# Rewriting the ending of a gated cross-attention and feed-forward kernel, where no next group fills the engines

### What is the reference?

```python
# x (8, 1024, 512) f32, ctx (8, 64, 256); 16 heads of 32; Wo, Wq 512x512; ternary weight 512x512
def block(x, ctx):
    xn = layernorm(x)
    q, k, v = xn @ Wq + bq, ctx @ Wk + bk, ctx @ Wv + bv          # split into 16 heads
    attn = softmax(q @ k.T / sqrt(32))                            # 64 keys
    x = x + tanh(g_xattn) * (concat_heads(attn @ v) @ Wo + bo)
    s = max(act_scale, 1e-5)
    xq = clip(round(layernorm(x) / s), -127, 127) * s
    return x + tanh(g_ffn) * (xq @ (ternary_weight - 1).T + bias)
```

### Which lines change?

The ending alone is rewritten; the loop stays as it is. The four row maxima of G1 come sooner on VectorE; output projections of G0 are cut in two halves that stand between the scores. On ScalarE the four pairs of exponentials of G1 run in a row, and deviations and scaled norms of G0 follow them. The y of G0 and its feed-forward results are put into the score banks, and the feed-forward of G1's tiles 2 and 3 into the `ps_tr` banks. The second norm's last steps, clip, transposing DMA and store of G1 work in parts of two, one and one tiles (`LAST_PARTS`) where they worked in two parts of two. GpSimd adds the biases between these steps in a new order.

```diff
@@ -64,6 +64,7 @@
 
 G0, G1 = G - 2, G - 1
 B1 = G1 // GPB
+LAST_PARTS = ((0, 2), (2, 3), (3, 4))
 
 
 def has(g):
@@ -209,7 +210,20 @@
         y_rounded, yqT_ready = sem("y_rounded"), [sem("yqT_ready0"), sem("yqT_ready1")]
         x1_biased, ffn_done, out_ready = sem("x1_biased"), sem("ffn_done"), sem("out_ready")
 
+        yqT_last = sem("yqT_last")
+
         block = ctx.enter_context(nc.Block())
+
+        def score_bank(t):
+            return ps_score[:, t // 2, t % 2 * 512:(t % 2 + 1) * 512]
+
+        def y_bank(g, t):
+            return score_bank(t) if g == G0 else ps_tr[:, 1 - t % 2, :]
+
+        def ffn_bank(g, t):
+            if g == G0:
+                return score_bank(t)
+            return y_bank(g, t) if g == G1 and t >= 2 else ps_proj[:, t % 2, :]
 
         def kv_bank(n):
@@ -309,17 +323,19 @@
             sp.dma_start(res[:, 1, :, :], x_g[G1]).then_inc(res_loaded[1], 16)
             transpose_yq(G0, 0)
             transpose_yq(G0, 1)
-            for n in range(2):
-                sp.wait_ge(ffn_done, T * G0 + 2 * n + 2)
-                transpose_yq(G1, n)
+            for n, (first, last) in enumerate(LAST_PARTS):
+                sp.wait_ge(ffn_done, T * G0 + last)
+                sp.wait_ge(yq_ready, 2 * G1 + n + 1)
+                sp.dma_start(yqT[:, first:last, :, :].rearrange("p t c n -> p (t c) n"),
+                             yq[:, first:last, :].rearrange("p t d -> p (t d)"),
+                             transpose=True).then_inc((*yqT_ready, yqT_last)[n], 16)
             sp.wait_ge(out_ready, T * (G0 + 1))
             sp.dma_start(out_g[G0], res[:, 0, :, :]).then_inc(out_stored[0], 16)
-            for n in range(2):
-                sp.wait_ge(out_ready, T * G1 + 2 * n + 2)
-                sp.dma_start(out_g[G1][:, 2 * n:2 * n + 2, :],
-                             res[:, 1, 2 * n:2 * n + 2, :]).then_inc(out_stored[1], 16)
...
...
-            def project_out(g, s, t):
+            def project_out(g, s, t, ks=range(C)):
                 if t >= 2:
                     pe.wait_ge(x1_ready, T * g + t - 1)
 
                 pe.wait_ge(attT_ready, T * g + t + 1)
                 ts = slice(t * P, (t + 1) * P)
-                for k in range(C):
+                for k in ks:
                     last = split_mm(ps_proj[:, t % 2, :],
                                     ((attT_hi[:, k, ts], wo_hi[:, k, :]), (attT_hi[:, k, ts], wo_lo[:, k, :]),
                                      (attT_lo[:, k, ts], wo_hi[:, k, :])), k == 0, k == C - 1)
-                last.then_inc(wo_done, 1)
+                if ks[-1] == C - 1:
+                    last.then_inc(wo_done, 1)
 
             def feed_forward(g, s, t):
-                if t >= 2:
+                if g == G0 or g == G1 and t >= 2:
+                    pe.wait_ge(y_rounded, T * g + t + 1)
+                elif g == G1:
+                    pe.wait_ge(x1_ready, T * g + t + 3)
+                elif t >= 2:
                     pe.wait_ge(out_ready, T * g + t - 1)
-                elif has(s + 1):
+                else:
                     pe.wait_ge(qT_ready, C * (s + 1) + t + 3)
+                if g == G1 and t == T - 1:
+                    pe.wait_ge(yqT_last, 16)
                 else:
-                    pe.wait_ge(x1_ready, T * g + t + 3)
-                pe.wait_ge(yqT_ready[t // 2], 16 * (g + 1))
+                    pe.wait_ge(yqT_ready[t // 2], 16 * (g + 1))
                 for k in range(C):
-                    last = pe.matmul(ps_proj[:, t % 2, :], yqT[:, t, k, :], wt_T[:, k, :],
+                    last = pe.matmul(ffn_bank(g, t), yqT[:, t, k, :], wt_T[:, k, :],
                                      start=k == 0, stop=k == C - 1)
                 last.then_inc(ffn_done, 1)
 
@@ -563,33 +587,32 @@
             score_for_max(G1, B1, 1, 1)
             transpose_att(G0, 2)
             transpose_att(G0, 3)
-            project_out(G0, G1, 0)
+            project_out(G0, G1, 0, range(0, 2))
             score_for_max(G1, B1, 1, 2)
             score_for_max(G1, B1, 1, 3)
-            project_out(G0, G1, 1)
+            project_out(G0, G1, 0, range(2, C))
             transpose_max(G1)
-            project_out(G0, G1, 2)
+            project_out(G0, G1, 1, range(0, 2))
             score(G1, B1, 1, 0)
             score(G1, B1, 1, 1)
+            project_out(G0, G1, 1, range(2, C))
+            score(G1, B1, 1, 2)
+            project_out(G0, G1, 2, range(0, 2))
+            score(G1, B1, 1, 3)
+            project_out(G0, G1, 2, range(2, C))
             project_out(G0, G1, 3)
-            score(G1, B1, 1, 2)
-            score(G1, B1, 1, 3)
             for t in range(T):
                 apply_v(G1, B1, 1, t)
                 if t >= 2:
                     transpose_att(G1, t - 2)
-            for t in range(T):
+            project_out(G1, G, 0)
+            transpose_att(G1, 2)
+            transpose_att(G1, 3)
+            for t in range(1, T):
                 project_out(G1, G, t)
-                if t == 0:
-                    transpose_att(G1, 2)
-                    transpose_att(G1, 3)
-            for t in range(T):
-                if t < 2:
-                    pe.wait_ge(x1_ready, T * G1 + t + 3)
+            for t in range(T):
                 feed_forward(G0, G, t)
             for t in range(T):
-                if t < 2:
-                    pe.wait_ge(out_ready, T * G0 + t + 3)
                 feed_forward(G1, G, t)
 
 
@@ -643,13 +666,15 @@
 
             def scaled_norm2(g, slot, t):
                 act.wait_ge(ln2_done, T * g + t + 1)
-                if t >= 2:
+                if g == G0:
+                    act.wait_ge(att_ready, T * G1 + t // 2 + 3)
+                elif t >= 2:
                     act.wait_ge(y_rounded, T * g + t - 1)
                 elif t == 1 and has(g + 1):
                     act.wait_ge(maxT_ready, g + 2)
                 else:
                     act.wait_ge(attT_ready, T * (g + 1))
-                nc.scalar.activation(ps_tr[:, 1 - t % 2, :], res[:, slot, t, :], ACT.Identity, scale=a2[:, t:t + 1],
+                nc.scalar.activation(y_bank(g, t), res[:, slot, t, :], ACT.Identity, scale=a2[:, t:t + 1],
                                      bias=nb2[:, t:t + 1]).then_inc(y_ready, 1)
 
             def high_attT(s, t):
@@ -750,26 +775,23 @@
 
             high_attT(G0, 2)
             high_attT(G0, 3)
-            deviation2(G0, 0, 0)
-            deviation2(G0, 0, 1)
             max_rows(G1)
+            for c in range(C):
+                probabilities(G1, c)
+            for t in range(T):
+                deviation2(G0, 0, t)
+            for t in range(2):
+                high_attT(G1, t)
             scaled_norm2(G0, 0, 0)
             scaled_norm2(G0, 0, 1)
-            probabilities(G1, 0)
-            deviation2(G0, 0, 2)
-            probabilities(G1, 1)
-            probabilities(G1, 2)
-            deviation2(G0, 0, 3)
-            probabilities(G1, 3)
+            for t in range(2, T):
+                high_attT(G1, t)
             scaled_norm2(G0, 0, 2)
             scaled_norm2(G0, 0, 3)
-            for t in range(T):
-                high_attT(G1, t)
-            deviation2(G1, 1, 0)
-            deviation2(G1, 1, 1)
+            for t in range(3):
+                deviation2(G1, 1, t)
             scaled_norm2(G1, 1, 0)
             scaled_norm2(G1, 1, 1)
-            deviation2(G1, 1, 2)
             deviation2(G1, 1, 3)
             scaled_norm2(G1, 1, 2)
             scaled_norm2(G1, 1, 3)
...
@@ -1018,46 +1040,66 @@
                 add_attention(g, slot, t)
                 mean2(g, t)
 
+            def variance2_last(n):
+                first, last = LAST_PARTS[n]
+                dve.wait_ge(sq2_done, T * G1 + last)
+                V.tensor_scalar(ve2[:, first:last], sq2[:, first:last], 1.0 / D, EPS,
+                                ALU.mult, ALU.add).then_inc(ve2_done, 1)
+
+            def shift2_last(n):
+                first, last = LAST_PARTS[n]
+                dve.wait_ge(rstd2_done, 2 * G1 + n + 1)
+                V.tensor_scalar(a2[:, first:last], rstd2[:, first:last], consts[:, 2:3], None,
+                                ALU.mult).then_inc(a2_done, 1)
+                dve.wait_ge(a2_done, 2 * G1 + n + 1)
+                for t in range(first, last):
+                    V.tensor_scalar(nb2[:, t:t + 1], nmean2[:, t:t + 1], a2[:, t:t + 1], None,
+                                    ALU.mult).then_inc(ln2_done, 1)
+
             row_max(G1, 0)
+            row_max(G1, 1)
             low_attT(G0, 2)
-            row_max(G1, 1)
-            low_attT(G0, 3)
-            attention_of(G0, 0, 0)
             row_max(G1, 2)
             row_max(G1, 3)
-            attention_of(G0, 0, 1)
+            low_attT(G0, 3)
+            for t in range(T - 1):
+                attention_of(G0, 0, t)
+            low_p_last(G1)
+            attention_of(G0, 0, T - 1)
             variance2(G0, 0)
-            attention_of(G0, 0, 2)
```

(116 more changed lines are left out.)

### What did one profiled run look like?

The page is one execution under the profiler, slowest core; times in us unless marked ns, Lnnn a source line. Parts: engine busy times, 40 slices in busy tenths (PEclk is TensorE's granted clock), DMA queues, the critical chain, the costliest instruction groups (busy, mean ns, idle before and its releaser), DMA issues.

```text
span 646.3 us, 12391 instructions
## 1 busy us (share of the span) xinstructions
PE 586.2 (91%) x4727; PEld 293.9 (45%) x4756; DVE 484.7 (75%) x1026; ACT 397.5 (62%) x614; POOL 416.7 (64%) x343
## 2 busy tenths in 40 slices
PE   2769899999999999999999999999999999998494
PEld 1333545444454545444454545444454545454341
DVE  5997678878687878778687878778687866757464
ACT  3846775666858475666858475666858474553640
POOL 4644749395776849396676849496675848182663
PEclk9889999999999999999999999999999999999798
DMA  8958132917355362916355362917356252313104
GB/s 303 289 131 228 42 61 58 245 33 229 66 200 87 121 157 58 245 35 227 66 198 89 126 154 53 249 33 229 65 199 89 87 127 66 108 33 131 26 8 162
DMA packets 128314, 82.60 MB, mean 128 GB/s; under 512 B 119040, under 2 KB 119552, under 8 KB 122368
## 3 DMA queue, kind: packets, MB, share of 16 engines
q1 hardware_dynamic: 128256, 81.81, 47.8%
HBM read 38.80 MB, written 16.78 MB: 86 GB/s over the span
## 4 chain that ended last, share of the span: by engine, by line
PE 30%; DVE 27%; ACT 25%; issue 10%; POOL 5%; DMA 2%; SPq 1%; DVEq 0%; ACTq 0%; POOLq 0%
PE ps_proj L330 21%; ACT p L634 9%; ACT pT_hi L636 7%; DVE res L861 5%; ACT qT_hi L618 4%; DVE res L830 4%; DVE nmax L823 3%; PE ps_tr L422 3%; DVE pT_lo L806 3%; POOL res L1103 3%; PE ps_score L363 2%; ACT ps_tr L652 2%; DVE qT_lo L818 2%; DVE attT_lo L877 2%; ACT y L641 2%
## 5 line engine op out<-in xcount | busy, mean ns | idle before, releaser
L330 PE MATMUL ps_proj<-xnT,wq_hi 128*128 128x512 f16 x512 | 154.9, 385 | 3.3 <-DMA xnT<-xn_hilo 3.3
L1092 POOL TENSOR_TENSOR pT_lo<-p,pT_hi 128x1024 f16<-128x1024 f32 x48 | 101.6, 2129 | 51.3 <-ACT pT_hi L636 51.3
L599 ACT ACTIVATE attT_hi<-ps_tr 128x512 f16<-128x512 f32 x64 | 38.1, 598 | 131.5 <-PE ps_tr L422 131.5
L1081 POOL TENSOR_TENSOR xn_hilo<-xn,xn_hilo 128x512 f16<-128x512 f32 x64 | 76.0, 1197 | 49.5 <-ACT xn_hilo L599 49.5
L330 PE MATMUL ps_proj<-wo_hi,attT_hi 128*128 128x512 f16 x256 | 97.5, 381 | 5.0 <-DVE attT_lo L877 5.0
L330 PE MATMUL ps_proj<-xnT,wq_lo 128*128 128x512 f16 x256 | 98.0, 383 | 0.0
L330 PE MATMUL ps_proj<-wo_lo,attT_hi 128*128 128x512 f16 x256 | 97.0, 379 | 0.0
L330 PE MATMUL ps_proj<-wo_hi,attT_lo 128*128 128x512 f16 x256 | 97.0, 379 | 0.0
L818 DVE SCALAR_TENSOR_TENSOR qT_lo<-ps_proj,bqk,qT_hi 128x512 f16<-128x512 f32 x64 | 47.9, 749 | 54.0 <-ACT qT_hi L618 54.0
L1103 POOL TENSOR_TENSOR res<-res,bias_b 128x512 f32<-128x512 f32 x64 | 79.3, 1272 | 10.8 <-DVE pT_lo L806 10.8
L1077 POOL TENSOR_TENSOR rstd<-ve,half 128x2 f32<-128x2 f32 x32 | 22.5, 702 | 91.2 <-DVE ve L841 91.2
(11 more groups left out here) (105 smaller groups left out, 1182.2 us busy)
## 6 DMA issues: line engine op xcount, KB each, us to landing
res<-in_x SPq DMA_DIRECT2D x16, 1024.0 KB, 5.8
x_in<-in_x SPq DMA_DIRECT2D x15, 1024.0 KB, 7.0
out_x<-res SPq DMA_DIRECT2D x15, 1024.0 KB, 4.8
x_in<-in_x SPq DMA_DIRECT2D x2, 512.0 KB, 4.7
y<-in_L_xattn_Wq SPq DMA_DIRECT2D x1, 1024.0 KB, 8.2
pT_hi<-in_L_ffn_ternary_weight SPq DMA_DIRECT2D x1, 1024.0 KB, 5.9
att<-in_L_xattn_Wo SPq DMA_DIRECT2D x1, 1024.0 KB, 7.8
out_x<-res SPq DMA_DIRECT2D x2, 512.0 KB, 3.3
```

Source lines behind the costliest of these rows:

```text
L330: last = pe.matmul(dst, lhsT, rhs, start=k0 and n == 0, stop=k1 and n == len(pairs) - 1)
L1081: gp.tensor_tensor(xn_hilo[:, t, 1, :], xn[:, t % 2, :], xn_hilo[:, t, 0, :], ALU.subtract).then_inc(xn_split, 1)
L1092: gp.tensor_tensor(pT_lo[:, 2 * c:2 * c + 2, :].rearrange("p a n -> p (a n)"), p32[:, c % 2, :], pT_hi[:, 2 * c:2 * c + 2, :].rearrange("p ...
```

### How fast was the old version?

| what | before |
|---|---|
| median of 3 runs | 649.42 us |
| the profiled execution, its time | 648.07 us |
| its span in the profile | 646.3 us |
| TensorE busy in the span | 586.2 us (91%) |
| VectorE / ScalarE / GpSimd busy | 484.7 (75%) / 397.5 (62%) / 416.7 us (64%) |
| TensorE busy in 600 to 610 us | 2.06 of 10 us, mean granted clock 0.85 |
| TensorE busy in 630 to 640 us | 5.31 of 10 us, mean granted clock 0.83 |

### What was expected?

The prediction took a chain through the last group's attention, not an engine's throughput, to bound the kernel. Its terms, 8 - 3 + 6 = 11 us of gain, went with a forecast of 638.8 us, between 635.0 and 643.5.

### What happened to the run time?

Faster: a run takes 1.7% less time than it did.

The changed kernel takes 638.71 us (median of 4 runs, 636.8 to 639.16) against 649.33 us of the kernel before in the same comparison: a ratio of 0.983, 95% interval 0.981 to 0.985, 10.6 us less. The profiled execution has a span of 637.4 us; TensorE is busy for 588.9 us of it (92%).

What follows compares the result with a forecast made beforehand.

Steps and rivals of the forecast that it cites:

- The first term: Last group's attention: without deviations and clip in the chain, value products start near 602, some 8 us earlier.
- the second: After the value products start: four postponed deviations, norms and roundings share VectorE, ScalarE and GpSimd, costing perhaps 3 us.
- the third: Kernel's end: last transposing DMA freed from the feed-forward; it, clip and store move one tile, about 6 us back.
- The first exponential: ScalarE, last group: with only half a projection before the scores it runs near 592.5, 5.3 us earlier.
- GpSimd's three subtractions: From first exponential to first value product: about 9.4 us instead of 12.0, limited by these, 2.1 us each.
- The wait named in it: At the end: the last transposing DMA (3.04 us, from 637.18) no longer waits for feed-forward, now in score banks.
- the smaller parts of the last norms: At the end: DMA, clip and store move one tile instead of two, counted within about 6 us back.
- The way to the other side: Postponed norms put the last group's divisions and norms back by over 11 us, small DMAs queue: 652 us; slower, chance 0.04.

### Why was the prediction right?

The time (638.8 us said, 638.71 us measured) is right, closer than its sum: the three terms add up to 11 us, the rows show 9.7 us. The first term is right within a microsecond, the second about right in size, the third too large; a gain of the clock, which the prediction put at nothing, made up for part of what the third lacks. That the time was hit within 0.1 us is luck.

**The main cause.** The ending was bound by the last group's attention: TensorE stood idle for 6.45 us, because the probabilities came late, behind norms, deviations and a clip of the group ahead. The change puts these behind the probabilities, and that group's y (the scaled norm that is to be rounded) into the score banks. The two together, with the feed-forward in its old banks and the last norms in two parts as before, took 641.42 us against 648.95 us: 7.5 us, nearly three quarters of the gain. With the early probabilities alone and y left in the two transposing banks the kernel took 648.28 us against 648.61 us, no gain: the last group's transposes then waited 6.41 us for the roundings to clear these banks. With the old order of the probabilities and most of the rest of the change it took 648.53 us, no gain either. What is not shown is whether y could stay in the transposing banks if its norms came behind the last group's transposes; no run tried it.

**Value products some 8 us earlier.** Right in mechanism and nearly in size: 7.4 us, counted from the start of the ending. The first exponential came 5.2 us earlier where 5.3 was said. From there to the value products it took 9.78 us where 9.4 was said. The limit was said to be GpSimd's three subtractions; in the trace it is as much TensorE itself, whose output projections of the group ahead run on to 602.98 us, level with VectorE's last low part. TensorE waits only 0.23 us at that point, so sooner probabilities alone would win no more than that there.

**Moved work, perhaps 3 us.** About right, but it does not show where one looks first. From the first value product to the first output projection of the last group it took 6.00 us before and 5.95 us after, as if the moved work cost nothing. There the prediction left out the clock. Behind its 6.45 us of idling TensorE ran the value products at a granted clock of 0.50, and after the change at 1.00. In the kernel before, 28 matmuls put into that idle stretch to no other purpose kept the clock at 1.00, made the whole 1.6 us faster (646.97 against 648.61 us) and this stretch 4.77 us long. So the clock gives back about 1.2 us here (6.00 - 4.77), and the moved work costs as much (5.95 - 4.77): TensorE waits 1.40 us for the low part of the transposed attention (0.21 before). More is paid behind it. The transposing DMA of the last group's first two tiles starts 15.82 us after the first output projection, where it started 13.75 us after it: 2.1 us later, partly because VectorE now rounds the last two tiles of the group ahead in between (1.27 us, which puts the second tile's addition off by 0.8 us), partly because the new order puts the third tile's addition ahead of the first pair's norm and the fourth tile's reciprocal root ahead of its clip. So the moved work cost 2.0 us with the 0.8 us alone, or 3.3 us with all 2.1: an estimate from these rows, as no run parts them.

**About 6 us back at the end.** This term was the one of the wrong size: 2.3 us by the traces (9.7 us in all less 7.4 us), 2.7 us by runs (641.42 us without the changes to the end, 638.71 us with them); counted only from the first pair's DMA on, it is 4.3 us. The wait named in it did vanish, but it was short: the last pair's transposing DMA began at 637.18 us, behind the feed-forward of the group ahead (that one's results, not the last group's, are now in the score banks), and its tiles had been clipped by 634.39 us.

```profile
633.35 1.04 POOL L1088 TENSOR_SCALAR yq<-yq 128x1024 bf16<-128x1024 bf16 x1 [2.96 <-DVE yq L855]
```

So 2.8 us were there to be won by it. And taking it away uncovered the next limit: the first pair's DMA lands at 628.25 us, and TensorE, idle for 4.36 us until then, does its next eight matmuls at a granted clock of 0.51, in 3.54 us where the following eight take 1.78 us. The prediction also counted the smaller parts of the last norms as a gain. With two parts in place of three the kernel took 638.67 us, and with the feed-forward of the group ahead back in the projection banks 638.62 us, both the same as the changed kernel: what each brings beside the other is nothing. That the low clock costs 1.8 us at this place (3.54 - 1.78) is read from rows; no run kept TensorE busy there. It was paid before the change too: behind 4.41 us of idling, the granted clock was 0.57 in 633.8 to 637.2 us.

**The way to the other side.** That the postponed norms, in strict order on their engines, put the last group's divisions and norms back by over 11 us did not happen in the changed kernel. In a smaller size it happened where y stayed in the transposing banks: 7.4 us were won at the value products, and at the transposes 2.05 us of them were left (27.58 us from the start of the ending, against 29.63 before).

**Sum.** Said: 8 - 3 + 6 = 11 us, which would be 638.4 us. In the traces, from the start of the ending to the end of the span: 7.42 (earlier value products) + 1.23 (clock) - 1.18 - 2.07 (moved work and new order, before and behind the first output projection) + 4.32 (from the first pair's DMA on) = 9.72 us. The medians differ by 10.6 us. The 0.9 us between come from which execution was profiled: that of the kernel before took 648.07 us, 1.26 us below its median, that of the changed kernel 639.16 us, 0.45 us above its own, and its ending began 0.82 us later.

### What carries over to other kernels?

Moving work off a critical chain pays only if the memory that this work holds is out of the chain's way as well: ask of every postponed result which bank it occupies and who needs that bank next. A new order that was worth 0.3 us with its results in the wrong banks was worth 7.5 us with them in idle banks and the order that goes with that, so test pairs, not only parts. And at the end of a kernel count a removed wait only down to the next one: 6 us were counted for freeing a DMA and some 2.5 us came, because the DMA had waited only 2.8 us and another one landed close behind it.

### What was not expected of the hardware?

VectorE and GpSimd held each other up, by about a whole instruction in two places. After the change a VectorE product of two elements for each partition, 0.23 us in the median of its 30 runs, took 1.24 us once; the rows of VectorE and GpSimd in that stretch:

```profile
606.01 1.24 DVE L868 TENSOR_SCALAR a<-rstd,consts 128x2 f32<-128x2 f32 x1
```

```profile
601.78 3.53 POOL L1141 TENSOR_TENSOR res<-res,bo_b 128x512 f32<-128x512 f32 x2
605.26 0.71 POOL L1119 TENSOR_TENSOR rstd<-ve,half 128x2 f32<-128x2 f32 x1
605.94 1.28 POOL L1141 TENSOR_TENSOR res<-res,bo_b 128x512 f32<-128x512 f32 x1
```

The small product ends at 607.25 us, just behind GpSimd's bias addition, which ends at 607.22. It happens the other way too: two bias additions from 601.78 us took 3.53 us, about 1 us more than two of the usual 1.27 us, while VectorE's last low part ran from 601.73 to 602.95 us. Not every product is held: one of a single element for each partition took 0.20 us in the middle of a GpSimd addition (621.30 to 622.57 us):

```profile
621.54 0.20 DVE L1052 TENSOR_SCALAR a<-rstd,consts 128x1 f32<-128x1 f32 x1
```

The Trainium skill, "GPSIMD Engine Reference", section 8 (Key points), says that GpSimd shares its SBUF interfaces with VectorE and contends with VectorE instructions "in a 2-port perf mode or with two SBUF inputs". The rows agree that the two engines hold each other up: the low part has two inputs in SBUF; in which mode the small product runs, no row here shows.
